# Earlier weight loads, four staging tiles and a contiguous scratch layout in an attention + ternary FFN layer

### Which function is being tuned?

```python
def attn(x):                      # windowed attention, 16 heads, window 128
    q, k, v = heads(x @ wq + bq), heads(x @ wk + bk), heads(x @ wv + bv)
    ...                           # scores over three blocks of 128 keys, band mask, softmax
    return out @ wo + bo

def weight_quant(w):
    scale = 1.0 / clip(mean(abs(w)), 1e-5)
    return clip(round(w * scale), -1, 1) / scale

def ffn(x):                       # 1024 -> 4096 -> 1024
    h = bit_linear(x, w1)         # act_quant(x) times weight_quant(w1)
    h = silu(depthwise_conv1d(h, conv_w, conv_b))
    return bit_linear(h, w2)

x = x + layernorm(attn(layernorm(x)))
x = x + layernorm(ffn(layernorm(x)))
```

### What does the change do?

Three edits. The tiles `wsb` are allocated before b1, and the loads of wq and wk are issued at the start of b1 in place of b2. `wstage` has four tiles in place of two, so that a load waits for the sum of four pieces before it. The scratch tensor of w1 is laid out in eight parts of 128 x 4096, in the order in which b5 reads it: a load reads 8 KB in one stretch per partition where it read eight stretches of 1 KB, and each ternary tile of w1 is stored in two halves of 1 KB per partition where it was stored in one of 2 KB.

```diff
-    dw1b = nc.dram_tensor("w1b16", [4, 128, NC * 1024], BF16, kind=iknd).ap()
+    dw1b = nc.dram_tensor("w1b16", [8, 128, 4096], BF16, kind=iknd).ap()
...
+    wsb = [[alloc(f"wsb{s}_{c}", [128, D], BF16) for c in range(NC)] for s in range(2)]
     xin = [alloc(f"xin_{i}", [128, D], F32) for i in range(2)]
...
     p = Plan()
+    for c in range(NC):
+        wq_ld[c] = p.op("gpsimd", lambda e, c=c: e.dma_start(
+            out=wsb[0][c][:], in_=dw["wq"][c * 128:(c + 1) * 128, :]), inc=sGq, amt=16)
+    for c in range(NC):
+        wk_ld[c] = p.op("gpsimd", lambda e, c=c: e.dma_start(
+            out=wsb[1][c][:], in_=dw["wk"][c * 128:(c + 1) * 128, :]), inc=sGk, amt=16)
...
-    wstage = [alloc(f"wstage_{i}", [128, 1024], F32) for i in range(2)]
+    wstage = [alloc(f"wstage_{i}", [128, 1024], F32) for i in range(4)]
...
-        slot = idx % 2
-        wl = [(sV, red_done[idx - 2])] if idx >= 2 else []
+        slot = idx % 4
+        wl = [(sV, red_done[idx - 4])] if idx >= 4 else []
...
-                              dw1b[q, :, ch * 1024:(ch + 1) * 1024], 0))
+                              [(dw1b[q * 2 + half, :, ch * 512:(ch + 1) * 512],
+                                half * 512, (half + 1) * 512) for half in range(2)], 0))
...
-                    tstate["sp"][slot] = p.op("sync", lambda e, dst=dst, slot=slot, k=k: e.dma_start(
-                        out=dst, in_=tern2b[k % 2][:, :]), waits=[(sV, n2s[k])],
-                        inc=sSp[slot], amt=16)
+                    for pi, (dst, c0, c1) in enumerate(tern_jobs[k][1]):
+                        tstate["sp"][slot] = p.op("sync", lambda e, dst=dst, c0=c0, c1=c1, slot=slot, k=k: e.dma_start(
+                            out=dst, in_=tern2b[k % 2][:, c0:c1]),
+                            waits=[(sV, n2s[k])] if pi == 0 else [],
+                            inc=sSp[slot], amt=16)
...
-        g = q // 2
-        half = q % 2
-        src = dw1b[g, :, :].rearrange("p (c h) -> p c h", h=1024)[
-            :, :, half * 512:(half + 1) * 512]
+        src = dw1b[q, :, :]
```

More of the change, by code:

```diff
@@ L240, in build_nc @@
     p = Plan()
+    wq_ld = [0] * NC
+    wk_ld = [0] * NC
+    wv_ld = [0] * NC
+    for c in range(NC):
[4 more added lines that the diff above has]
+            out=wsb[1][c][:], in_=dw["wk"][c * 128:(c + 1) * 128, :]), inc=sGk, amt=16)
     for j in (-1, NJ):
@@ L302, in build_nc @@
     free("bvrow", "borow")
-    wsb = [[alloc(f"wsb{s}_{c}", [128, D], BF16) for c in range(NC)] for s in range(2)]
-    wstage = [alloc(f"wstage_{i}", [128, 1024], F32) for i in range(2)]
+    wstage = [alloc(f"wstage_{i}", [128, 1024], F32) for i in range(4)]
     pq = [alloc(f"pq_{i}", [128, 512], F32, "psum") for i in range(4)]
@@ L309, in build_nc @@
     p = Plan()
[L310 to L318, removed]
     red_done = []
@@ L474, in build_nc @@
     free(*[f"wsb{s}_{c}" for s in range(2) for c in range(NC)],
-         "wstage_0", "wstage_1", "pq_0", "pq_1", "pq_2", "pq_3", "pms")
+         "wstage_0", "wstage_1", "wstage_2", "wstage_3",
+         "pq_0", "pq_1", "pq_2", "pq_3", "pms")
     B2 = [alloc(f"B2_{t}", [128, D], BF16, side="right") for t in range(NT)]
@@ L491, in build_nc @@
             tern_jobs.append((dw1t[ch * 128:(ch + 1) * 128, q * 1024:(q + 1) * 1024],
-                              dw1b[q, :, ch * 1024:(ch + 1) * 1024], 0))
+                              [(dw1b[q * 2 + half, :, ch * 512:(ch + 1) * 512],
+                                half * 512, (half + 1) * 512) for half in range(2)], 0))
     for ch in range(HCH):
         tern_jobs.append((dw2t[ch * 128:(ch + 1) * 128, :],
-                          dw2b[:, ch * 1024:(ch + 1) * 1024], 1))
+                          [(dw2b[:, ch * 1024:(ch + 1) * 1024], 0, 1024)], 1))
     tstate = {"sp": [0, 0, 0, 0]}
@@ L543, in tern_steps @@
                     slot = k % 4
-                    dst = tern_jobs[k][1]
-                    tstate["sp"][slot] = p.op("sync", lambda e, dst=dst, slot=slot, k=k: e.dma_start(
-                        out=dst, in_=tern2b[k % 2][:, :]), waits=[(sV, n2s[k])],
-                        inc=sSp[slot], amt=16)
+                    for pi, (dst, c0, c1) in enumerate(tern_jobs[k][1]):
[3 more added lines that the diff above has]
+                            inc=sSp[slot], amt=16)
                     tstate.setdefault("t2b", [0, 0])[k % 2] = tstate["sp"][slot]
```

### Where does the old version spend its time?

One profiled execution on the slowest core, in us unless ns is written; L12 is line 12 of the kernel. 1 busy time (PEld: TensorE's weight loads), 2 busy tenths in 40 slices (PEclk: granted clock), 3 DMA queues, 4 the chain that ended last, 5 costly groups with the idle time before them and its releaser, 6 DMA issues.

```text
span 2104.4 us, 23954 instructions; the slowest of 8 cores (2088.4 to 2104.4 us)
## 1 busy us (share of the span) xinstructions
PE 1179.3 (56%) x6594; PEld 626.6 (30%) x6594; DVE 1018.3 (48%) x2332; ACT 558.8 (27%) x1256; POOL 331.6 (16%) x383
## 2 busy tenths in 40 slices
PE   2179940334435763444257877576767666555445
PEld 1134420111112321221045654353525343332112
DVE  3533673567776445777400175335253536254351
ACT  1223100222223541111023553241505142221100
POOL 0100000444456870000011110010101000000000
PEclk9999975555555556777667889888988988657588
DMA  2487424544543013233465634534535444434054
GB/s 74 126 204 181 120 73 147 168 155 164 177 168 130 1 30 77 63 77 80 83 182 171 217 123 141 199 121 162 185 133 194 167 150 151 170 99 161 0 187 143
DMA packets 102328, 281.78 MB, mean 134 GB/s; under 512 B 28083, under 2 KB 36532, under 8 KB 93878
## 3 DMA queue, kind: packets, MB, share of 16 engines
q1 hardware_dynamic: 75270, 188.88, 27.9%
q0 software_dynamic: 26928, 91.37, 15.7%
HBM read 258.32 MB, written 33.56 MB: 139 GB/s over the span
## 4 chain that ended last, share of the span: by engine, by line
PE 19%; DMA 17%; issue 5%; DVE 5%; ACT 4%; DVEq 0%; ACTq 0%; SPq 0%; POOL 0%; POOLq 0%
DMA w1h<-w1b 10%; PE pM L1000 8%; PE pA L931 7%; DMA w2b<-w2b 6%; PE pC L960 4%; ACT H L966 2%; DVE out L1014 1%; ACT Ab L942 1%; DVE x4b L1035 1%; DVE stat L1018 1%; DVE stat L1020 0%; PE pX L1118 0%; ACT L1024 0%; DVE out L1029 0%; ACT L966 0%
## 5 line engine op out<-in xcount | busy, mean ns | idle before, releaser
L931 PE MATMUL pA<-x3w,w1h 128*128 128x256 bf16 (+1 forms) x2304 | 306.1, 283 | 105.3 <-DMA w1h<-w1b 104.6
L1066 DVE TENSOR_REDUCE apar<-H 128x256 f32<-128x2048 f32 x32 | 116.2, 3633 | 459.6 <-ACT H L966 459.6
L624 POOL TENSOR_TENSOR expm<-expraw,sb_mask 128x384 bf16<-128x384 bf16 (+1 forms) x256 | 240.5, 956 | 354.7 <-ACT expraw L618 299.7
L1000 PE MATMUL pM<-w2b,H2q 128*128 128x512 bf16 x1024 | 248.3, 401 | 71.7 <-DMA w2b<-w2b 71.5
L931 PEld LDWEIGHTS pA<-x3w,w1h 128*128 128x128 bf16 x2304 | 227.2, 107 | 163.3 <-issue 116.1
L960 PE MATMUL pC<-Ab,diag 128*128 128x256 bf16 x768 | 150.9, 313 | 133.4 <-ACT H L966 93.1
L582 PE MATMUL pod<-VA,expm 128*128 128x65 bf16 x768 | 103.0, 228 | 207.9 <-DVE B L592 104.2
L618 ACT ACTIVATE expraw<-psc,negC 128x384 bf16<-128x384 f32 (+1 forms) x256 | 144.9, 567 | 263.0 <-PE psc L611 230.7
L913 POOL DMA_DIRECT2D w1h<-w1b x72 | 63.7, 885 | 756.2 <-PE pA L931 645.4
L942 ACT ACTIVATE Ab<-pA,mwc 128x256 bf16<-128x256 f32 (+1 forms) x288 | 129.3, 449 | 178.1 <-PE pA L931 173.0
L1000 PEld LDWEIGHTS pM<-w2b,H2q 128*128 128x128 bf16 x1024 | 101.2, 102 | 219.8 <-issue 121.9
(11 more groups left out here) (133 smaller groups left out, 1221.3 us busy)
## 6 DMA issues: line engine op xcount, KB each, us to landing
w1h<-w1b POOLq DMA_DIRECT2D x72, 1024.0 KB, 6.6
w2b<-w2b SPq DMA_DIRECT2D x64, 1024.0 KB, 5.7
wstage<-w1t SPq DMA_DIRECT2D x64, 512.0 KB, 6.6
wstage<-w2t SPq DMA_DIRECT2D x64, 512.0 KB, 4.3
xin<-x SPq DMA_DIRECT2D x16, 512.0 KB, 3.9
w1b<-tern2b SPq DMA_DIRECT2D x32, 256.0 KB, 2.1
w2b<-tern2b SPq DMA_DIRECT2D x32, 256.0 KB, 2.2
xre<-x SPq DMA_DIRECT2D x16, 512.0 KB, 5.4
```

The costliest lines, as they stand in the source:

```text
L624: mask_done[sl] = p.op("gpsimd", lambda e, sl=sl, c0=c0, c1=c1: e.tensor_tensor(expm[sl][:, c0:c1], expraw[sl][:, c0:c1], mask01[:, c0:c1] ...
L931: last = p.op("tensor", lambda e, j=j, hs2=hs2, d=d, slotp=slotp, mv=mv, width=width: e.matmul(pA[slotp][:, 0:width], w1h[j % 2][:, d * 51 ...
L1000: last = p.op("tensor", lambda e, sm=sm, hcx=hcx, tsl=tsl, ofs=ofs, b=b, qq=qq, slot=slot: e.matmul(pM[slot][:, :], H2q[sm % 2][:, hcx * 2 ...
L1066: apar_d[s][g3] = p.op("vector", lambda e, g3=g3: e.reduce_max(apar[:, g3 * 256:(g3 + 1) * 256], H2.ap().rearrange("p (c n) -> p n c", c=H ...
```

### What were the times without the change?

| | |
|---|---|
| time, median of 2 runs | 2108.18 us (2106.81 to 2109.54) |
| profiled execution, its own time | 2105.9 us |
| its span on the slowest core | 2104.4 us (all cores: 2088.4 to 2104.4) |
| TensorE matmul / VectorE / ScalarE busy | 56% / 48% / 27% of the span |
| share of the chain that ended last: w1h loads, matmuls into pM, matmuls into pA, w2b loads | 10%, 8%, 7%, 6% |

### What happened to the run time?

Change in run time: -3.3%.

The kernel after takes 2036.74 us (median of 11 runs, 2032.63 to 2056.31) beside 2111.11 us for the kernel before (10 runs): ratio 0.967, 95% interval 0.9637 to 0.9702, which is 70 us off. The profiled execution has a span of 2030.0 us on its slowest core (2001.5 to 2030.0), with the granted clock averaging 0.750 to 0.755 on all cores.

What follows compares the result with a forecast made beforehand. The prediction held that each edit acts where a DMA ends the wait. Its terms, 14 + 20 + 12 = 46 us off 2108.2 us, gave 2062 us, range 2034 to 2086.

Steps and rivals of the forecast that it cites:

- the first two terms: Before attention: early loads of wq and wk save about 14 us, four staging tiles at the projection block's end 20 us.
- 14 us for wq and wk: Q's 28.1 us wait for wq goes; slower layer norm takes 12 to 15 us back, net about 14 us saved.
- 20 us for the four tiles: Last 24 sums behind V's evacuation, 67 us in all: four loads in flight give roughly 2 us each, 20 us off.
- w1's layout: FFN w1h loads: about 0.9 us off some 34 waits, 30 us at most, part turning into other waits; 12 us taken.
- The strongest way to the other side: Layer norm loses the whole 28 us, four loads share a full rate: about 2096 us; within 2% had 0.42.
- The halved stores beside attention: Stores of w1 in halves lie beside attention and cost nothing that ends it.

### Why was the prediction right, and which term was mis-sized?

The forecast of a faster kernel, 2062 us in a range of 2034 to 2086, held: 2036.7 us were measured, at the fast end, 70 us off where 46 were forecast. **The main cause of the gain has two halves of about the same size. One is the time between the release of a w1 tile and the landing of its next load: with the new layout of w1 alone the kernel took 0.9835 of its time before (35 us off). The other is the early load of wq and wk together with the four staging tiles: these two, without the layout, took 0.9826 (37 us off).** The product, 0.966, is the measured 0.967.

- *The sum of the first two terms held (34 us forecast, 37 measured), but not as two terms.* The prediction took 14 us for wq and wk, the 28 us of Q's wait less 12 to 15 us by which the loads slow the normalisation, and 20 us for the four tiles. The 14 came out close, partly by luck, since both of its parts were too large: in the median core Q's wait was 26 us, of which 1.6 are left, and the normalisation became 9 us longer (82 us from the first load of x to the last transposes, where it was 73), so that Q started 16 us earlier. And neither edit brings its term alone. The early loads alone gave 6 us: V then waited 8.8 to 14.5 us for VectorE, whose 40 sums come first and had used the time of the old wait. The four tiles alone gave 17.5 us: their loads stretched Q's wait for wq from 28.1 to 38.6 us. Together attention started 42 us earlier in the median core, where the two alone gave 5 and 17. The prediction priced each edit by itself and did not ask what the other had to do with it.
- *The mis-sized term is w1's layout: 12 us forecast, 35 measured.* The step was "0.9 us off some 34 waits is 30 us at most; part of it turns into waits for ScalarE or w2b, so I take 12". What failed is the second half of it: nothing turned into those other waits. In the median core TensorE's waits for w1 in the FFN, without the one ahead of the first matmul, fell from 80 to 48 us, about the 30 us that the prediction called the most; its waits for w2b stayed (70.3 us before, 70.1 after), and those of the convolution for ScalarE fell from 92.5 to 89.5. The 0.9 us was too small as well: the load became 1.3 us shorter in the slowest cores (6.6 to 5.3), 1.8 in the median core. Up to 0.36 us of that is GpSimd's issuing instruction (885 to 528 ns), which the comparison with the loads of w2, issued from another queue, could not show. The stages gained 39 us in the traces and the waits 32. Of the rest, 3 us are those waits for ScalarE, and 3.5 the matmuls of the first two steps (70.2 to 66.7 us, at a mean granted clock of 0.85 and then 0.89).
- *That it is the chain of two tiles, and not the load on the DMA engines, was shown from both sides.* With 1.89 us of idle GpSimd work ahead of each w1 load, the kernel after gave back 27 us though the loads landed in 5.2 us. With a third tile and the old 1 KB stretches, the kernel before took 2023.28 us, ratio 0.9574, though each load landed in 7.5 us. With two tiles, the next load into a tile has just one group of matmuls to hide under, 3.4 to 3.7 us at full clock against a load of 5 to 7.
- *The strongest way to the other side did not come.* It was that the early loads cost the normalisation the whole 28 us, and that four loads in flight share a rate that is already full. The normalisation lost 9 us. From the end of V to the last sum the DMA moved 238 GB/s, where it had moved 162, and TensorE's wait there fell from 69.9 to 43.8 us, 26 us where 20 were forecast.
- *The halved stores beside attention cost about 3 us, where the prediction had nothing.* In the median core attention took 425.7 to 427.3 us in the five kernels with whole stores and 429.5 to 431.9 in the three with halved ones.

The Trainium skill, "DMA: Bandwidth & Descriptors", section "Specifications", gives 512 B as the least transfer for line rate, by which 1 KB stretches need not be slow. The run with three tiles agrees so far, with 265 GB/s in such stretches. The same page, section "Anatomy of one DMA — SWDGE (gpsimd) path", calls descriptor generation "small, variable". If the time of the issuing instruction is that generation, which no run separates, it is 0.36 us of difference here, about a quarter of the 1.3 us.

### What carries over to other kernels?

With two tiles, write down the chain: release of the tile, issue, landing, use. If one group of work is shorter than the time from issue to landing, as here with 3.4 to 3.7 us against 5 to 7, every pair of groups pays for it, and it is worth trying a third tile before a quicker load (90 us against 35 here). When two edits act on neighbouring waits, look for work that uses the first wait: taking that wait away moves the bill to this work (6 us and 17.5 us alone, 37 together). Do not read a stage from one core's waits: before the change, two cores took 101.5 us for the same two FFN steps, one with 24 us of waits for w1 and 77 of matmuls at a clock of 0.77, the other with 32 and 69 at 0.87. Take waits and matmuls together, and over all cores.

### What did the runs show of the hardware that was not expected?

- In the slowest core before the change, a TensorE wait of 3.5 us in the first two FFN steps was followed by a group of 32 matmuls in 6.4 us (mean granted clock 0.56 to 0.57), where the next group took 3.4 us (1.00). The wait's length did not settle it: in the slowest core after the change two groups took 8.8 us behind a wait of 2.3 us and 7.2, at full clock, behind waits of 3.4 and 3.6.
- The mean clock of this stage was 0.77 to 0.87 over the eight cores before, 0.81 to 0.93 after, 0.94 to 0.98 with a third tile, and 0.76 to 0.85 with the idle work ahead of each load. Before, cores at 0.77 took 101.4 to 102.2 us for it and cores at 0.85 to 0.87 took 96.1 to 104.0, so that the lower clock cost no time that can be seen.
- GpSimd's time to issue a 1 MB load depends on how it is cut: 885 ns with eight stretches of 1 KB per partition, 528 ns with one of 8 KB (591 ns behind the idle multiplications).
- Two GpSimd multiplications took 1.36 us, and the next issue began another 0.54 us after them, so that 1.89 us stood ahead of it.
